# Decoder layers on one core: row numbers of routed tiles in a ring of their own, and the product that turns the softmax maximum in another bank and place of the order

## The edit

Two things change. First, DVE copies each routed tile's column of row numbers into a ring of its own, `s_n`, with one more instruction per tile in `q_y_`; the indirect DMA reads its row numbers there, and `load_slot` waits for `q_y_` of the tile that had the buffer before (`q_yc`) where it waited for that tile's indirect DMA to have landed (`l_sy`). Second, `r_turn_` writes columns 256 to 383 of bank 1 instead of bank 0. It moves from the start of a step (lag 5) to the end of the step ahead of it (lag 4), and `r_mc_` on ACT moves likewise, to the place just ahead of the copy of the turned rows (`turned_rows`). The waits that kept bank 0 in order fall away, among them that of `d_pv_` for `r_mc_`, and waits for bank 1 come in.

```diff
--- before.py
+++ after.py
@@ -500,6 +500,7 @@
         f_passed, f_mine = A(NSLOT, E), A(NSLOT, E)
         s_w = [A(1) for _ in range(2)]
         s_pick = [A(E) for _ in range(2)]
+        s_n = A(YR).bitcast(I32)
         s_y = [v[:].rearrange("p k t -> p (k t)") for v in xT + inT] + [A(D) for _ in range(YR - 4)]
         h_out = [xs[0][:], xs[1][:]] + s_y[YR - HR + 2:]
         assert A.at <= scores_at
@@ -845,7 +846,7 @@
 
             def load_slot(t):
                 if not t.peeled or t.b >= SR:
-                    sp.wait_ge(l_sy[t.ring(NY, SR)], 16 * (t.lap(NY, SR) + 1))
+                    wait(sp, q_yc, t, 1, back=SR)
                 tile = sp.value_load(f_src[0:1, t.b:t.b + 1], min_val=0, max_val=NTILE - 1)
                 sp.dma_start(s_x[t.ring(SR)], grid_tiles[:, bass.ds(tile, 1), :].rearrange("p a w -> p (a w)"))\
                     .then_inc(l_sx[t.ring(SR)], 16)
@@ -1067,7 +1068,7 @@
                     pool.wait_ge(l_sy[half], 16 * (t.b // NY))
                 wait(pool, q_yc, t, 1)
                 hold(pool)
-                number = s_x[t.ring(SR)].bitcast(I32)[:, D + E + half:D + E + 1 + half]
+                number = s_n[:, t.ring(YR):t.ring(YR) + 1]
                 pool.indirect_dma_start(ys, bass.IndirectOffsetOnAxis(ap=number, axis=0), s_y[t.ring(YR)], None,
                                         compute_op=ALU.add).then_inc(l_sy[half], 16)
 
@@ -1527,6 +1528,8 @@
                 wait(pe, normed.again(E_), t, 1)
                 if t.b + 4 < B:
                     wait(pe, d_qkc.again(1), turn(t.b + 4), 4)
+                if t.b + 2 < B:
+                    wait(pe, r_mc, turn(t.b + 2), 1)
                 wait(pe, f_lc, t, 1, back=1)
                 transposes(bank[1], lambda k: X[:, t.b, k * P:(k + 1) * P], KC, P).then_inc(f_tp.sem, 1)
 
@@ -1587,10 +1590,8 @@
 
             def r_turn_(t):
                 wait(pe, r_part, t, 4)
-                wait(pe, d_y.again(1), t, 1, back=2)
-                if t.b == 0:
-                    wait(pe, d_bk.again(0), turn(B - 1), 1)
-                pe.matmul(bank[0][:, 0:P], r_parts, r_ident, start=True, stop=True).then_inc(r_mp.sem, 1)
+                wait(pe, f_lc, t, 1, back=3)
+                pe.matmul(bank[1][:, D:D + P], r_parts, r_ident, start=True, stop=True).then_inc(r_mp.sem, 1)
 
             def r_second_(t):
                 wait(pe, r_mc, t, 1)
@@ -1628,6 +1629,8 @@
                 def d_proj_(t, n=n, round=round, weight=weight):
                     wait(pe, xt_done.again(XT[round]), t, 1)
                     wait(pe, d_qkc.again(n), t, 4, back=1)
+                    if n == 1 and t.b > 1:
+                        wait(pe, r_mc, turn(t.b - 2), 1)
                     if t.peeled and t.b == 0:
                         pe.wait_ge(l_dw[n], 16 if n == 0 else 48)
                     for i in range(2 - n):
@@ -1674,10 +1677,7 @@
                     else:
                         wait(pe, e_vc, t, 1)
                         wait(pe, r_exp, t, NQ)
-                        if t.b < B - 1:
-                            wait(pe, r_mc, turn(t.b + 1), 1)
-                        else:
-                            wait(pe, d_y.again(1), t, 1, back=1)
+                        wait(pe, d_y.again(1), t, 1, back=1)
                     for g in range(NQ):
                         for i in range(QH):
                             m = pe.matmul(bank[0][32 * i:32 * i + 32, g * P:(g + 1) * P], d_v[t.p][:, QH * g + i, :],
@@ -1692,22 +1692,20 @@
 
                 def d_out_(t, n=n, weight=weight):
                     wait(pe, d_atc.again(n), t, 1)
-                    if n == 0 and t.b == B - 1:
-                        wait(pe, r_mc, turn(0), 1)
-                    elif n == 0:
+                    if n == 0 and t.b < B - 1:
                         wait(pe, d_vc, turn(min(t.b + 2, B - 1)), 1)
                         wait(pe, d_y.again(n), t, 1, back=1)
                     product(out_bank(n, t), [d_atT[t.p][:, k, :] for k in range(KC)],
                             [weight(3)[:, k, :] for k in range(KC)]).then_inc(d_op.sem, 1)
 
                 one, two = (lambda stage: stage if n == 0 else None), (lambda stage: None if n == 0 else stage)
-                rounds.append([(one(d_pT_(0)), 5), (two(r_begin_), 4), (two(r_turn_), 5), (one(d_proj_), 3),
+                rounds.append([(one(d_pT_(0)), 5), (two(r_begin_), 4), (one(d_proj_), 3),
                                (one(d_pT_(1)), 5), (one(d_scores_), 4), (one(c_scatter_), 0), (one(e_late_), 0),
                                (one(d_pT_(2)), 5), (one(d_v_), 3), (one(d_pT_(3)), 5), (one(d_out_), 6),
                                (one(d_turn_), 2), (one(d_pv_), 5),
                                (two(d_pv_), 6), (two(d_proj_), 3), (two(r_second_), 5), (two(f_turn_), 7),
                                (two(h_fill_(1)), 6), (two(d_out_), 6), (two(f_lg_), 7), (two(h_fill_(0)), 5),
-                               (two(h_fill_(2)), 6), (two(r_next_), 3), (two(d_turn_e_), 2),
+                               (two(h_fill_(2)), 6), (two(r_next_), 3), (two(d_turn_e_), 2), (two(r_turn_), 4),
                                (two(f_first_pos_), 7), (two(h_fill_(3)), 7)])
             chained(pe, rounds)
 
@@ -2055,7 +2053,7 @@
                 def r_mc_(t):
                     wait(act, r_mp, t, 1)
                     wait(act, r_tp, t, NQ, back=2)
-                    act.copy(r_mT[t.p], bank[0][:, 0:P]).then_inc(r_mc.sem, 1)
+                    act.copy(r_mT[t.p], bank[1][:, D:D + P]).then_inc(r_mc.sem, 1)
 
                 def r_exp_(r):
                     def stage(t):
@@ -2071,10 +2069,10 @@
                 rounds.append([(one(d_pTc_(0)), 5), (one(d_exp_(3)), 5), (one(d_qkc_), 3), (one(d_pTc_(1)), 5),
                                (one(d_pTc_(2)), 5), (one(d_exp_(0)), 4), (one(d_pTc_(3)), 5), (one(d_exp_(1)), 4),
                                (one(turned_rows), 2), (one(d_exp_(2)), 4), (one(e_late_), 0),
-                               (two(r_mc_), 5), (two(d_qkc_), 3), (two(h_fill_(1)), 6), (two(r_exp_(0)), 5),
+                               (two(d_qkc_), 3), (two(h_fill_(1)), 6), (two(r_exp_(0)), 5),
                                (two(f_copy_), 7), (two(r_exp_(1)), 5), (two(r_exp_(2)), 5), (two(f_logit_), 7),
                                (two(r_exp_(3)), 5), (two(h_fill_(0)), 5), (two(h_fill_(2)), 6),
-                               (two(turned_rows), 2), (two(h_fill_(3)), 7)])
+                               (two(r_mc_), 4), (two(turned_rows), 2), (two(h_fill_(3)), 7)])
             chained(act, rounds)
 
 
@@ -2731,6 +2729,8 @@
                 elif t.b >= YR - HR + 2:
                     dve.wait_ge(l_hs[t.b - YR + HR], 16 * (DONE // HR))
                 wait(dve, q_w, t, 1)
+                dve.tensor_copy(s_n[:, t.ring(YR):t.ring(YR) + 1],
+                                s_x[t.ring(SR)].bitcast(I32)[:, D + E + t.p:D + E + t.p + 1])
                 dve.tensor_scalar(s_y[t.ring(YR)], bank[6 + t.p][:, 0:D], s_w[t.p], None, ALU.mult).then_inc(q_yc.sem, 1)
 
             rolled(dve, [(q_mul_, 1), (q_y_, 2), (q_w_, 0)], 2 * UR, NSLOT)
```

## The computation

```python
# cross-attention, 16 heads of 16
q, k, v = x @ Wq.T, context @ Wk.T, context @ Wv.T          # split into heads
scores = einsum('bhqd,bhkd->bhqk', q, k) * SCALE
scores = where(causal, scores, -inf)
y = einsum('bhqk,bhkd->bhqd', softmax(scores), v)
x = layernorm(x + y @ Wo.T + bo)
# routed feed-forward: 16 experts, each token goes to 4 of them
topk_idx, tw = _route(x, router_w, bias)
combine = (one_hot(topk_idx, E) * tw[..., None]).sum(1)
y = einsum('etf,efd->etd', silu(x @ gate_w) * (x @ up_w), down_w)
routed = einsum('etd,te->td', y, combine)
x = layernorm(x + routed + shared_expert(x))
```

## Where the time went without the edit

| what | value |
| --- | --- |
| time, median of 3 | 872.52 us |
| the profiled execution's own time | 871.62 us |
| its span in the profile | 869.8 us |
| PE busy over the span | 798.1 us (92%) |
| DVE, ACT, POOL busy over the span | 524.1, 446.5, 475.0 us |
| steady cross-attention, 406 to 525 us: PE, DVE, ACT, POOL busy | 105.41, 90.75, 49.12, 70.01 of 119 us |
| routed tiles, 640 to 840 us: PE, DVE, ACT, POOL busy | 195.57, 73.20, 111.14, 114.60 of 200 us |

### One profiled run, no edit

How to read it: one execution, slowest core, us unless ns; L and a number is a source line. 1 busy time by engine, 2 the same in 40 slices (tenths; PEclk the granted TensorE clock), 3 DMA queues, 4 the chain that set the end, 5 groups by cost and what they waited for, 6 DMA issues and landing times. The chain is left out here.

```text
span 869.8 us, 22391 instructions
## 1 busy us (share of the span) xinstructions
PE 798.1 (92%) x7178; PEld 646.6 (74%) x7179; DVE 524.1 (60%) x1560; ACT 446.5 (51%) x1141; POOL 475.0 (55%) x665
## 2 busy tenths in 40 slices
PE   6989799889998999987899989999979999999995
PEld 3666589666887888775677765556968999999964
DVE  3778648838126888886677897884323333333326
ACT  2566465344417888884344433213545555555624
POOL 4988456500035555534465663577786555555545
PEclk9999999999999999999999999999999999999999
DMA  9610011100049999992511101656567656566546
GB/s 329 211 61 12 13 56 44 31 7 19 25 133 313 287 306 331 274 305 69 200 39 39 36 16 73 213 191 226 134 124 118 97 92 99 88 100 94 95 84 249
DMA packets 86937, 113.81 MB, mean 131 GB/s; under 512 B 8256, under 2 KB 77888, under 8 KB 86336
## 3 DMA queue, kind: packets, MB, share of 16 engines
q1 hardware_dynamic: 71680, 90.70, 35.0%
q0 software_dynamic: 14448, 19.34, 13.6%
q10 hardware_dynamic: 720, 2.63, 0.8%
HBM read 48.61 MB, written 64.05 MB: 130 GB/s over the span
## 5 line engine op out<-in xcount | busy, mean ns | idle before, releaser
L1116 PE MATMUL bank<-arena 128*128 (+6 forms) x964 | 266.4, 413 | 16.4 <-ACT arena L1829 8.7
L1116 PEld LDWEIGHTS bank<-arena 128*128 128x128 f32 (+1 forms) x964 | 168.2, 191 | 75.6 <-issue 43.6
L1116 PEld LDWEIGHTS bank<-arena,rows 128*128 128x128 f32 x1264 | 152.6, 191 | 6.1 <-issue 1.5
L1116 PE MATMUL bank<-arena,rows 128*128 128x128 f32 x1264 | 154.5, 275 | 0.5 <-ACT arena L2095 0.5
L2105 ACT COPY rows<-arena 128x1024 f32 x79 | 82.6, 1045 | 28.6 <-issue 24.9
L2723 DVE TENSOR_TENSOR arena<-arena,bank 128x256 f32<-128x256 f32 x79 | 33.4, 422 | 104.0 <-ACT arena L2090 104.0
L1071 POOL DMA_INDIRECT ys<-arena x39 | 60.7, 1556 | 43.7 <-DVE arena L2734 37.4
L1000 POOL DMA_INDIRECT grid<-X,arena x64 | 63.2, 988 | 25.5 <-issue 19.2
L2090 ACT ACTIVATE arena<-bank 128x256 f32<-128x256 f32 x79 | 30.4, 384 | 75.7 <-PE bank L1116 75.7
L1116 PE MATMUL bank<-xT,arena 128*128 128x128 f32 x512 | 66.9, 279 | 1.6 <-ACT xT L1799 1.6
L1116 PE MATMUL bank<-arena,inT 128*128 128x256 f32 (+1 forms) x192 | 59.6, 435 | 7.2 <-DMA arena<-in_a_w 5.6
(11 more groups left out here) (323 smaller groups left out, 1579.8 us busy)
## 6 DMA issues: line engine op xcount, KB each, us to landing
grid<-arena SPq DMA_DIRECT2D x1, 37264.0 KB, 133.6
arena<-in_f_w SPq DMA_DIRECT2D x18, 768.0 KB, 6.5
arena<-grid SPq DMA_DIRECT2D x79, 137.0 KB, 2.6
arena<-ys SPq DMA_DIRECT2D x8, 512.0 KB, 7.1
inT<-in_ctxT SPq DMA_DIRECT2D x30, 128.0 KB, 2.0
X<-in_x SPq DMA_DIRECT2D x1, 2048.0 KB, 15.6
arena<-in_c_w SPq DMA_DIRECT2D x2, 1024.0 KB, 7.2
ys<-arena SPq DMA_DIRECT2D x1, 2048.0 KB, 10.2
```

The source lines that it names most:

```text
L1116: m = pe.matmul(o, lhs[k], rhs[k], start=k == 0, stop=k == n - 1)
```

## Measured

Faster: a run takes 0.68% less time than it did.

The changed kernel takes 865.22 us (median of 7), against 871.57 us for the kernel before in the same comparison: ratio 0.9932, 95% interval 0.9911 to 0.9953, 6.35 us less by the medians.

The account below looks back on a forecast made before the run. TensorE was taken to bound the steady cross-attention, busy 105.41 of 119 us. From 872.5 us, 8.6 for the cross-attention and 1 for earlier loads were subtracted, giving about 863 us, range 859 to 867.5 us.

Parts of the forecast that it names:

- this wait and its 9.6 us: Steady cross-attention: TensorE's values product waits for ScalarE's copy of the turned maximum, 9.6 us in 15 waits, which the change removes.
- the 1 us forecast for the ring: Routed tiles: TensorE waits only 2.6 us for loads, and earlier loads can give back about 1 us of it.
- ScalarE, copying the maximum first, would hand over the turned rows too late: Cross-attention step: turned rows come about 0.3 us later, near 462.9, which just fits before the projection that reads them.
- the turning product would wait for GpSimd: Cross-attention, strongest opposing case: this wait holds later work, 0.3 us more in 15 steps, about 877 us; chance of slower 0.03.
- the 9.6 us of waits less 1 us, 8.6: Cross-attention gain: the 9.6 us of waits go, less about 1 us where steps come too close.
- DVE's added copy of one column: Routed tiles: one column copied per tile on VectorE, busy 73.20 of 200 us there, costs nothing on the path.
- What follows the cross-attention: After the cross-attention: the work is TensorE-bound too, so it moves forward whole.

## Afterwards

### Why the prediction was right, and where it was wrong

**The main cause.** The kernel went from 871.57 to 865.22 us because PE's values product no longer waits, in each step of the cross-attention, for ScalarE's copy of the next sequence's maximum. With that part alone (the turning product in bank 1 and in its new place, no ring of row numbers) the kernel took 863.12 us, ratio 0.9907, and its cross-attention 125.52 us; with the whole change the cross-attention fell from 132.61 to 125.59 us. Whether the bank or the place in the order does it, no run separates. The forecast named this wait and its 9.6 us. It gave 863 us for both parts; that the bank part alone came to that figure is partly luck, since the 1 us forecast for the ring is in it. The whole change stayed within the range of 859 to 867.5 us because this term carries it, and because the range was wide enough for the ring's wrong sign.

The forecast feared two things that didn't come true: that ScalarE, copying the maximum first, would hand over the turned rows too late, and that the turning product would wait for GpSimd. In the steady steps the copy of the turned rows ends at 459.20, ahead of the projection at 459.56, and the turning product waits for nothing.

**Mis-sized: what the cross-attention gives.** The forecast took the 9.6 us of waits less 1 us, 8.6; the profile of the changed kernel shows 7.0. The 9.6 us went, and about 2.7 us more of other waits in the same list (0.7 us of the self-attention's last output projection for the same copy, 0.7 us of the turning product for GpSimd's parts, 1.3 us of a first score product for a product that GpSimd makes). But about 4.5 us of waits came, and PE's busy time in the stretch rose from 116.02 to 116.77 us. Two things stand behind this.

The first is VectorE. In three late steps the second score product waits for DVE's maxima, 3.5 us where it had been one wait of 1.4, and the last output projection waits 1.1 us where it had been 0.5. In those steps DVE also does the routing of the first half of the sequences. After's timeline of DVE shows one of these steps, routing ahead of the reductions, and PE's timeline the wait:

```profile
502.71 0.29 DVE L2463 TENSOR_REDUCE arena<-arena 128x8 f32<-128x128 f32 x1
503.03 0.39 DVE L2464 TENSOR_TENSOR arena<-arena 128x128 f32<-128x128 f32 x1
503.46 0.29 DVE L2465 TENSOR_TENSOR arena<-arena,const 128x128 f32<-128x128 f32 x1
503.78 0.29 DVE L2466 TENSOR_REDUCE arena<-arena 128x8 f32<-128x128 f32 x1
504.16 1.29 DVE L2594 TENSOR_REDUCE arena<-bank 128x4 f32<-128x512 f32 x2
```

```profile
505.60 1.17 PE L1608 MATMUL bank<-arena 32*128 32x128 f32 x32 [0.81 <-DVE arena L2594]
```

With steps of 7.96 us the routing still fitted in; with steps of 7.21 us DVE is the slower engine where it has both. Two of these steps take 7.98 and 8.10 us from one first score product to the next, where the same steps took 7.98 and 8.12 us before: they gained nothing. This is read from the traces; no run took the routing away.

The second is TensorE's clock. Behind the longest of these waits, 2.00 us, the granted clock was 0.50 with the whole change (PE's timeline, and a stretch behind it):

```profile
513.53 1.68 PE L1608 MATMUL bank<-rows 32*128 32x128 f32 x32 [2.00 <-DVE arena L2594]
```

```profile
515.00:516.00 1.00, 1.00 (x37) 0.52 (x28) 1.00 (x3) 0.00 (x0) 0.00 (x0) 0.50 1.00 406
```

In one profile the same wait left the clock at 1.00, that of the kernel in which PE, much later, executes useless products ahead of tile 17:

```profile
510.09 1.17 PE L1608 MATMUL bank<-rows 32*128 32x128 f32 x32 [2.00 <-DVE arena L2597]
```

```profile
510.00:511.50 1.50, 1.41 (x64) 1.34 (x64) 1.40 (x4) 0.00 (x0) 0.00 (x0) 1.00 0.83 242
```

From that product to the last output projection it is 9.96 us with the fall of the clock and 8.43 us without, and the whole cross-attention without it took 123.80 us, 8.8 us less than before, with PE busy for 114.98 us. So the fall costs 1.5 us, about what is missing from the forecast. The fall stands in three of the four profiles that have this wait; why it is missing in the fourth, no run shows.

**Wrong in sign: the ring of row numbers.** The ring lets a tile's buffer be loaded again as soon as DVE has copied its row numbers and scaled its result, and not only when GpSimd's indirect DMA of it has landed. The forecast had such earlier loads give back 1 us of the 2.6 us that PE waits for loads. The ring alone made the kernel slower, 873.97 against 871.33 us (ratio 1.0027, 1.0015 to 1.0039). The step that failed is that the waits were taken as something that an earlier issue shortens, and as costing no more than their own length. All four were the back-pressure of GpSimd's list: three, at tiles 12 to 14, for buffers whose indirect DMA had yet to land (with the ring alone these waits are gone), and one at tile 17, which may be loaded only when all scatters of tokens into the tiles have landed. GpSimd issues the last of these scatters in a back-to-back list that the ring doesn't shorten. With the loads ahead of tile 17 free of it, PE ran through the tiles up to 16 at full pace and then stood for 6.95 us in one piece. Tile 17 came only 0.7 us sooner (62.31 us after the first of the 24 shared-expert products ahead of the tiles, against 63.02), and behind the wait the granted clock was 0.50, then 0.76, before it was full again, so the rest of the tiles took 183.09 us where it took 180.32. With the same wait filled by products that nobody reads the clock stayed at 1.00, the rest took 180.22 us, and the kernel 863.04 us. With GpSimd's last scatters put earlier in its list the wait was gone, and the kernel took 855.13 us.

The Trainium skill, page "TensorE: Matmul & The Clock Gate", section "Loop structure matters more than you think", says that a long wait for a DMA between matmuls lets the clock drop to half. This trace agrees: 0.50 granted behind a wait of 6.95 us for a load, and 1.00 in the kernel before, where the waits at these tiles came in pieces of 0.20 to 1.44 us.

**Held.** DVE's added copy of one column (0.15 us for one tile) lies off the path, as forecast: with the whole change and GpSimd's scatters put earlier PE is busy 160.23 of 160.40 us in the later tiles. What follows the cross-attention did move forward as a whole, up to the first tile: the 24 shared-expert products ahead of the tiles start 64.85 us behind the last output projection of the cross-attention before, and 64.88 us after.

### What to carry to other kernels

Before shortening a wait, ask what sets its end: where a later point waits for another engine's list (here tile 17 for GpSimd's last scatter), taking back-pressure away ahead of it only gathers the waiting there, and the thing to change is the order of that list. Waits of TensorE that are gathered into one can cost more than their length, here 2.8 us more: look at the granted clock behind the long one. And when a loop's step gets shorter, look for the steps in which another engine carries extra work, since there the gain is cut first.

### What the runs showed of the hardware that was not expected

- The granted clock was at half (0.50) behind an idle time of 6.95 us of TensorE, and the rest of the tiles took 2.8 us longer. Useless products of 6.17 us in the same place, with a wait of 1.30 us left, kept it at 1.00.
- An idle time of 2.00 us for DVE's maxima in the cross-attention was followed by a clock of 0.50 in three of four profiles, and by 1.00 in one. With the fall the next stretch took 9.96 us, without it 8.43 us.
- Parts of the program that the change doesn't touch differ between profiles by as much as the effect of the ring: the same transpose ahead of the cross-attention stood at 395.59 us before, 397.06 after, 393.89 with PE kept busy and 397.09 without the ring, and executions of the kernel before alone range from 869.50 to 873.48 us. So single spans were not compared, only stretches between two products.
